# Rows of maxima issued from ScalarE's queue, one stack load moved ahead of a spill, and the batch loop written out

### Which function is being tuned?

```python
# B, S, D = 16, 512, 512; 16 heads of 32 features
xn = layernorm(x)
qh, kh, vh = split(xn @ wq.T + bq), split(ctx @ wk.T + bk), split(ctx @ wv.T + bv)
scores = einsum('bhqd,bhkd->bhqk', qh, kh) / sqrt(32)
scores = where(mask == 0, -1e9, scores)
attn = softmax(scores, axis=-1)
out = einsum('bhqk,bhkd->bhqd', attn, vh)
x = x + out.transpose(0, 2, 1, 3).reshape(B, -1, D) @ wo.T + bo
x = x + experts(layernorm(x))          # top-k routing, silu, scatter-add
```

### Which lines change?

Three edits are made. The two transfers of maxima are issued by ScalarE instead of SyncE, the first right after `mx_hi` is written and the second after ScalarE's reading of a `k` projection. In a batch's third unit (`u == 2`) SyncE issues the stack load of six transfers and two context loads before the spill of `k` group 3, which stood ahead of them. The loop over batches becomes sixteen bodies, so that batch numbers are constants.

```diff
 def over_batches(eng, batches, body):
-    turn = 7
-    assert (batches - 2) % turn == 0
-    body(0, True, False)
-    with eng.Fori(0, (batches - 2) // turn) as i:
-        for j in range(turn):
-            body(i * turn + (j + 1), False, False)
-    body(batches - 1, False, True)
+    for b in range(batches):
+        body(b, b == 0, b == batches - 1)
...
 # SyncE
-            def stack_max(unit, u):
-                par, q0 = (u // 2) % 2, (u % 2) * QW
-                for row, src in ((0, mx_hi), (1, mx_lo)):
-                    sp.wait_ge(mx_split, 2 * unit + 1 + row)
-                    sp.dma_start(qs[ROWS_MAX + row:ROWS_MAX + row + 1, par, :, q0:q0 + QW].bitcast(F32),
-                                 src.bitcast(F32)).then_inc(mx_rows, 16)
...
-            stack_max(0, 0)
...
-                    if u == 2:
-                        spill_k(NG * b + 3, 3)
                     if u in (5, 6, 7) and not last:
                         spill_k(NG * (b + 1) + u - 5, u - 5)
                     if u % 2 == 0 and not (last and u == 6):
                         stack(NG * b + u // 2 + 1, (u // 2 + 1) % NG)
...
                                 load_ctx(b + 1, t)
+                        spill_k(NG * b + 3, 3)
                         spill_q(NG * b + 3, 3)
...
-                    if not (last and u == UNITS - 1):
-                        stack_max(unit + 1, (u + 1) % UNITS)
...
 # ScalarE
+            def stack_max(unit, u, row):
+                par, q0 = (u // 2) % 2, (u % 2) * QW
+                act.wait_ge(mx_split, 2 * unit + 1 + row)
+                act.dma_start(qs[ROWS_MAX + row:ROWS_MAX + row + 1, par, :, q0:q0 + QW].bitcast(F32),
+                              (mx_hi, mx_lo)[row].bitcast(F32)).then_inc(mx_rows, 16)
...
             maxima_hi(0)
+            stack_max(0, 0, 0)
+            stack_max(0, 0, 1)
...
                     exponentials(unit, 2, 1)
                     if not (last and u == UNITS - 1):
                         maxima_hi(unit + 1)
+                        stack_max(unit + 1, (u + 1) % UNITS, 0)
                     fill("a", "k")
+                    if not (last and u == UNITS - 1):
+                        stack_max(unit + 1, (u + 1) % UNITS, 1)
```

### What did one profiled run look like?

One profiled execution on the slowest core, in us unless ns is written; L12 is line 12 of the kernel. 1 busy time (PEld: TensorE's weight loads), 2 busy tenths in 40 slices (PEclk: granted clock), 3 DMA queues, 4 the chain that ended last, 5 costly groups with the idle time before them and its releaser, 6 DMA issues. The chain is left out here.

```text
span 3103.0 us, 52636 instructions
## 1 busy us (share of the span) xinstructions
PE 2855.7 (92%) x17729; PEld 2193.1 (71%) x17729; DVE 1820.1 (59%) x2758; ACT 1287.9 (42%) x2200; POOL 1524.8 (49%) x994
## 2 busy tenths in 40 slices
PE   5999999999999999999999971499999999999998
PEld 4667777777766777777776740388888888788887
DVE  4667776776776777677677747635353434435331
ACT  3555555555555555555555531013222222322221
POOL 2777677777777777777777753111111121111111
PEclk8999999999999999999999985599999999999999
DMA  5455455545445545454554522113233232313221
GB/s 163 111 150 158 127 147 145 168 128 161 147 124 163 158 127 148 145 168 129 157 152 124 138 74 88 54 28 109 50 86 86 59 98 54 99 40 104 68 48 21
DMA packets 147350, 349.44 MB, mean 113 GB/s; under 512 B 16240, under 2 KB 17520, under 8 KB 140976
## 3 DMA queue, kind: packets, MB, share of 16 engines
q1 hardware_dynamic: 132784, 312.98, 34.5%
q0 software_dynamic: 14336, 33.56, 6.0%
HBM read 227.33 MB, written 117.70 MB: 111 GB/s over the span
## 5 line engine op out<-in xcount | busy, mean ns | idle before, releaser
L676 ACT ACTIVATE probs<-ps_exp 128x512 f32<-128x512 f32 x1024 | 611.1, 599 | 525.7 <-PE ps_exp L507 507.4
L848 DVE TENSOR_REDUCE mx<-ps_max 128x1 f32<-128x512 f32 x1024 | 670.8, 684 | 215.5 <-PE ps_max L497 209.0
L995 POOL TENSOR_TENSOR psumk<-psumk,probs 128x1024 f32<-128x1024 f32 x256 | 612.0, 2391 | 17.3 <-ACT probs L676 1.8
L1679 POOL DMA_INDIRECT out<-y,idx_out x64 | 102.8, 1607 | 920.7 <-DVE y L1575 742.6
L995 POOL TENSOR_TENSOR psumk<-probs 128x1024 f32<-128x1024 f32 x128 | 304.2, 2377 | 389.0 <-PE ps_av L535 363.1
L507 PEld LDWEIGHTS ps_exp<-qs,ks 100*128 100x128 f32 x2048 | 373.9, 193 | 160.6 <-issue 85.0
L507 PE MATMUL ps_exp<-qs,ks 100*128 100x256 f32 x2048 | 438.9, 297 | 42.8 <-DMA qs<-rows 40.6
L497 PE MATMUL ps_max<-ks,qs 98*128 98x512 f32 x1024 | 406.3, 418 | 26.8 <-DMA ks<-k_parts 9.7
L1433 PE MATMUL ps_h<-exT_hi,ew_hi 128*128 128x512 f32 x1024 | 401.8, 392 | 1.5 <-DVE exT_lo L1551 1.5
L1433 PE MATMUL ps_h<-exT_lo,ew_hi 128*128 128x512 f32 x1024 | 399.2, 390 | 0.0
L1433 PE MATMUL ps_h<-exT_hi,ew_lo 128*128 128x512 f32 x1024 | 398.9, 390 | 0.0
(11 more groups left out here) (203 smaller groups left out, 4988.0 us busy)
## 6 DMA issues: line engine op xcount, KB each, us to landing
qs<-q_parts SPq DMA_DIRECT2D x192, 256.0 KB, 4.7
ks<-k_parts SPq DMA_DIRECT2D x192, 256.0 KB, 6.7
w_stage<-in_weights SPq DMA_DIRECT2D x48, 1024.0 KB, 4.8
tok<-in_x SPq DMA_DIRECT2D x32, 1024.0 KB, 6.3
k_parts<-k_st SPq DMA_DIRECT2D x64, 512.0 KB, 2.9
q_parts<-q_st SPq DMA_DIRECT2D x64, 512.0 KB, 5.7
ctx_f<-in_ctx SPq DMA_DIRECT2D x64, 256.0 KB, 7.7
out<-tok SPq DMA_DIRECT2D x64, 256.0 KB, 6.5
```

Source lines behind the costliest of these rows:

```text
L676: nc.scalar.activation(probs[:, kt, h, :], ps_exp[:, h, :], ACT.Exp, scale=SCALE).then_inc(exp_done, 1)
L848: nc.vector.tensor_reduce(out=mx[:, qt, pair:pair + 1], in_=ps_max[:, qt, :], axis=AX_X, op=ALU.max).then_inc(max_done, 1)
L995: nc.gpsimd.tensor_tensor(out=psumk[:, :, :], in0=probs[:, 0] if step == 0 else psumk[:, :, :], in1=probs[:, step + 1], op=ALU.add).then_i ...
L1679: pool.indirect_dma_start(out=out, out_offset=bass.IndirectOffsetOnAxis(ap=idx_out[:, i:i + 1], axis=0), in_=y[:, i % HTT, :], in_offset=N ...
```

### How fast was the old version?

| what | value |
|---|---|
| median of 3 runs | 3103.16 us (3097.3 to 3108.29) |
| profiled execution | 3104.78 us, span 3103.0 us |
| PE busy | 2855.7 us (92%) |
| DVE busy | 1820.1 us (59%) |
| ACT busy | 1287.9 us (42%) |
| POOL busy | 1524.8 us (49%) |
| stretch 700 to 1000 us | PE 288.00, DVE 209.75, ACT 166.47, POOL 222.80 us busy; granted clock 0.99; DMA share 0.53 |
| stretch 2000 to 3100 us (experts) | PE 1090.00 us busy; granted clock 1.00 |

### What was expected?

The prediction took TensorE to bound the kernel in the attention, with only its idle time to be won. Its gains summed to 47 us, less 5 us for ScalarE's transfers, leaving 42 us: 3061 us, range 3040 to 3094.

### Faster or slower?

Change in run time: -1.1%.

The changed kernel took 3065.94 us (median of 4 runs, 3062.96 to 3071.18) against 3100.23 us before on the same chip: ratio 0.9891, 95% interval 0.9865 to 0.9916. That is 34.3 us less. The two profiled executions differ by more, 3103.0 to 3061.1 us of span, and all of it falls in the attention: the last scores of the attention started at 1821.8 us before and at 1777.8 us after.

The account below looks back on a forecast made before the run.

Parts of the forecast that it names:

- the rows' own queue: Attention, rows of maxima: issued from ScalarE once written, in their own queue, they return four fifths of 40.6 us, some 32 us.
- TensorE's wait for `ks`: Attention, plain scores waiting for a stack load: with the spill's half megabyte behind it, about 8 of 9.7 us come back.
- they still share the DMA engines: Caveat on the rows issued from ScalarE: own queue, shared DMA engines; four fifths of 40.6 us still expected back.
- The loop: Batch loop written out: removes 1.81 us of idling at its turn and slow matmuls right after, some 3 us in all.
- The clock: TensorE in the attention: matmuls that ran slow after other gaps may give 4 us more.
- The 5 us taken off for its new work: ScalarE issues two transfers per unit, some where exponentials are due, in units also splitting context or normalising: 5 us lost.

### Why was the prediction right, and for the wrong part?

The time came out near the forecast (3066 against 3061 us, range 3040 to 3094). But the forecast gave most of the gain to the rows' own queue, and that part of the change, made alone, gave nothing. That the sum came out near is luck.

**The main cause is the order of two transfers.** With the stack load ahead of the spill of `k` in a batch's third unit, and nothing else changed, the kernel took 3073.05 us against 3105.87 us, ratio 0.9883 (0.9863 to 0.9902); the whole change measured 0.9891 (0.9865 to 0.9916). TensorE's wait for `ks` went from 9.7 us to none, as forecast (8 us), and with it one of 1.85 us in the first batch that the profile lists without a releaser. Its wait for the rows went from 40.6 to 31.0 us, although the rows were still in SyncE's queue: the fall lies in the fourth unit (20.0 to 9.8 us), whose rows go out behind this stack load, and the load had been issued about 2 us earlier. In its profiled execution TensorE idled 15.7 us less in all and spent 11.2 us less on the same matmuls. In a kernel with the whole change in which SyncE was still held for the spill's data, but issued the stack first, the wait for `ks` stayed away, and TensorE waited 38.4 us for the rows instead of 30.4 us. So it was the spill ahead of it, its issue and its half megabyte together, that had made the stack late; and part of what the rows gained is owed to SyncE no longer being held ahead of that load.

**The step that failed: issued by ScalarE, the rows would go out sooner and stand in a queue of their own, so that four fifths of the 40.6 us come back.** With the rows moved to ScalarE alone the wait grew to 45.8 us and the kernel took 3114.64 us, ratio 1.0023 (1.0009 to 1.0036). The runs showed three things in its place. First, the rows had not been issued late. In the kernel before, SyncE stood waiting for the maxima in all 128 units (its wait, and ScalarE writing the first row in the unit that the forecast read):

```profile
SPq L323 <- DVE rows L852: 764.1, 128, 15.9
```

```profile
1102.23 0.37 ACT L699 ACTIVATE rows<-ps_max 4x256 fp32r<-4x256 f32 x1 [0.39 <-PE ps_max L514]
```

The row was ready at 1102.60 us and SyncE issued it at 1102.63 us; over all units it issued the first row 0.03 us (at most 0.11 us) after it was made, and ScalarE does it in 0.03 us too. Issuing the bulk ahead of the rows never kept SyncE from them. Secondly, the rows were late for the bulk on the move, and another queue changed little in that (40.6 to 35.3 us in the second and fourth units): in the changed kernel, with the loads of a batch's first unit cut to one partition, the rows' wait fell from 30.4 to 12.9 us and the time to 3041.22 us. The forecast had a half-sentence on this, "they still share the DMA engines", and gave it one fifth; it was the larger part. The Trainium skill, "DMA: Bandwidth & Descriptors", section "Issuing engines are not separate DMA queues", states that transfers issued by different engines run on the same 16 DMA engines and interleave, and that several issuers save only issue time. This case's traces agree: 6.1 us from the rows' issue to TensorE's start behind 1.5 MB from another queue, and a start without any wait 4.2 us after the issue where these loads were cut. Thirdly, SyncE's wait for the maxima had held back the bulk that it issues next. Without it the store to `normed` went out at 599.79 us, ahead of rows issued at 602.89 us, and a new wait of 0.73 us appeared in the eighth unit; such waits came to 10.1 us in all batches, more than the 5.3 us won in the other units.

**The loop.** The forecast took 3 us for the writing out. Alone it measured 0.9962 (0.9946 to 0.9978), some 10 us of about 3100. The wait of 1.81 us at the loop's turn is gone in it. The Trainium skill, "Runtime: NRT & Kernel Launch", section "Instruction fetch mechanics", states that a taken branch whose target is not among the pages already fetched stalls the engine until it is fetched. The idling of 1.81 us that the kernel before shows there, with no engine or transfer to blame, agrees. On top of the other two edits the writing out adds nothing that can be told (0.9891 with it, 0.9903 without, intervals overlapping). What the rest of its 10 us alone is was not isolated.

**The clock.** The forecast gave 4 us to matmuls that had run slow after gaps. It was mis-sized: TensorE's busy time for the same matmuls fell by 22.6 us. The kernel before shows what a gap does, in TensorE's timeline,

```profile
663.96 0.73 PE L497 MATMUL ps_max<-ks,qs 98*128 98x512 f32 x2 [1.35 <-DMA ks<-k_parts]
665.40 0.79 PE L507 MATMUL ps_exp<-qs,ks 100*128 100x256 f32 x2 [0.71 <-DMA qs<-rows]
665.99 0.63 PE L435 MATMUL ps_job<-wo_hi,at_hi 128*128 128x512 f32 x1
666.42 0.63 PE L435 MATMUL ps_job<-wo_lo,at_hi 128*128 128x512 f32 x1
```

where two waits in a row, for the stack and for the rows, are followed by matmuls that start 0.43 us apart (512 columns in 0.43 us is the lower of the clock's two levels, 1.2 GHz); ahead of the waits the same kind started 0.23 us apart. Not every gap does this, and it does not take two: in the kernel before, waits of 0.93 and 0.97 us in a row (to 1000.69 us) and one of 2.57 us (to 1526.76 us) were followed by matmuls 0.23 us apart, while in the changed kernel one wait of 1.74 us (to 1053.35 us) was followed by matmuls 0.43 us apart. What decides it is not shown. The granted clock of that stretch (busy us and instructions of PE, PEld, DVE, ACT and POOL; then clock, DMA share, GB/s) says the same; first before, then after:

```profile
625.00:675.00 50.00, 46.93 (x310) 35.64 (x309) 35.67 (x57) 28.55 (x52) 42.22 (x28) 0.93 0.53 144
```

```profile
625.00:675.00 50.00, 49.12 (x372) 36.59 (x370) 38.64 (x62) 32.49 (x59) 41.03 (x27) 1.00 0.50 144
```

Over 34 stretches of 50 us from 75 to 1775 us, the granted clock's shortfall from full speed, (1 - clock) x 50 summed, is 27.5 us before and 5.5 us after, which is the size of the fall in busy time. It is 21.5 us with the stack first alone, 28.5 with the rows moved alone and 26.5 with the loop written out alone; 8 us with rows and stack moved and the loop kept, and 11 us with the whole change and SyncE held. So the shortfall fell most where both the stack's wait was gone and the rows' wait was cut into shorter ones. Each of these figures is one execution, but the mean granted clock of every execution shows much the same order: 0.956 to 0.965 before, 0.963 to 0.967 with the stack first alone, 0.967 to 0.969 with rows and stack moved and the loop kept, 0.966 to 0.968 with the whole change. The clock alone does not set the time: the kernels with 21.5 and 8 us took about the same (3073.05 and 3076.38 us), for in the second TensorE idled 242.5 us of its profiled execution and in the first 231.6 us.

**ScalarE.** The 5 us taken off for its new work did not come: TensorE waited 2.1 us for exponentials before and after. Where the loop was kept, that wait was 4.3 us with the rows moved alone and 5.3 us with rows and stack moved, but also 5.3 us with the stack first alone, where ScalarE issues no transfer. The surplus is one wait at the loop's turn (2.2, 3.1 and 2.7 us), so it is not shown to be a price of the transfers.

In the sum the misses offset one another: rows 10.2 us for 32, clock 22 us for 4, stack 9.7 us for 8. The two large ones have opposite signs, and nothing in the forecast made them so.

### What carries over to other kernels?

Where a small transfer that the critical engine waits for is late, compare first the time of its issue with the end of the instruction that made its data; if the two lie together, no other engine can issue it sooner. Then look at which bytes are moving when it is issued, and put those that nothing waits for soon behind those that are waited for next; here a second issuing engine made little room for it. Before taking a wait out of an engine that issues transfers, list what it issues next: that wait may be what keeps bulk traffic off a transfer that matters. A gap of the matrix engine can cost more than its length, in the slower matmuls behind it; which gaps do is left open here.

### What did the runs show that was not expected?

Half of the profiled gain, 22.6 of 41.9 us, is busy time of matmuls that the change does not touch: they ran at the higher clock for longer. And the edits do not add up as the ratios of each alone would: 0.9883 x 0.9962 x 1.0023 is 0.9868, while the change measured 0.9891; the interval (0.9865 to 0.9916) holds both, so whether they hinder one another stays open. The stack load first with the loop written out and the rows left in SyncE's queue was not tried.
